# Attention and a gated feed-forward layer on eight cores: weight loads paced, tail weights reordered, mixes in pairs

## What was changed

Loads of weights in the middle were eight issues in a row; they are now spread over about five blocks, each waiting for its block. The last weights are all kept in the four tail buffers, loaded in the order wo, wv, wr, wk; chunk 7's wo and chunk 6's wv no longer use the two buffers of the middle. `X` and `Y` handle two slices between drains. In the last two chunks ScalarE makes the product (1 - mu) * xp, and VectorE only the second step. TensorE waits for weights and operands at the first group of a stage instead of at each. Eight tiles of x are in flight instead of four, TensorE turns each tile as it comes, ScalarE waits for the small constants later, and the first projection weights are loaded after the second tile's statistics.

```diff
+XR = 8
-        if _wc < 0 or (_c == 7 and _name in ("wr", "wk")):
+        if _wc < 0 or _c == 7:
...
-W_TAIL = ("wr", "wk", "wo", "wv")
+W_TAIL = ("wo", "wv", "wr", "wk")
 for _buf, _name in enumerate(W_TAIL):
-    for _wc in (7, 8):
+    for _wc in (6, 7, 8):
...
-        "X": 1.05, "Y": 1.05, "Z": 0.3, "E": 1.1}
+        "X": 1.75, "Y": 1.75, "Z": 0.3, "E": 1.1}
-TR_LAG = 3
+TR_LAG = 5
...
-        return all(at_batch(what) < b for what in needs)
+        return all(at_batch(what) < b - 1 for what in needs)
...
     def run_sync(e):
         for i in range(NT):
-            if i >= 4:
-                e.wait_ge(s_xa, i - 3)
+            if i >= XR:
+                e.wait_ge(s_xa, i - XR + 1)
...
-        def weight_load(n):
+        def weight_load(b, n, k):
+
             name, wc, buf, before = W_SEQ[n]
-            if before is None:
+            if k:
+                e.wait_ge(s_sct, min(2 * b, NU))
+            elif before is None:
...
-            for k in range(CT):
-                e.dma_start(out=wf_sb[buf][:, k * D:(k + 1) * D],
-                            in_=wf_hbm[name][:, k * D:(k + 1) * D]).then_inc(d_wl[buf], 16)
+            e.dma_start(out=wf_sb[buf][:, k * D:(k + 1) * D],
+                        in_=wf_hbm[name][:, k * D:(k + 1) * D]).then_inc(d_wl[buf], 16)
...
-            w_at.setdefault(b, []).append(n)
+            for k in range(CT):
+                w_at.setdefault(b + 3 * k // 4, []).append((n, k))
...
     def run_scalar(e):
         e.wait_ge(s_const, 1)
-        e.wait_ge(d_wc, 64)
+        e.activation(nb_sb[:, 0:1], ceps2_c, AF.Ln, scale=1.0, bias=ceps2_c)
...
         def late_piece(stage, c, k):
+            if stage in "XY":
+                tmp, mu, signal = (0, mur_c, s_tmr) if stage == "X" else (CT, muk_c, s_tmk)
+                if c == 8:
+                    e.wait_ge(s_xr if stage == "X" else s_xk, CT * 8)
+                e.drain()
+                for j in (k, k + 1):
+                    e.activation(tmpl_sb[:, (tmp + j) * 256:(tmp + j) * 256 + 256],
+                                 xnT3[:, j, 15:15 + 256], AF.Copy,
+                                 scale=mu[1][:, j:j + 1]).then_inc(signal, 1)
+                return
...
             for what in PLAN[b]:
+                if what[0] in "XY" and what[1] >= 7:
+                    late_piece(*what)
+            for what in PLAN[b - 1]:
                 if on_act(what):
                     late_piece(*what)
...
         def mixed(dst, mu, c, k, signal):
+            x = [xnT3[:, j, 16:16 + tok(c)] for j in (k, k + 1)]
+            xp = [xnT3[:, j, 15:15 + tok(c)] for j in (k, k + 1)]
+            if c >= 7:
+                which = 0 if mu is mur_c else 1
+                tmp = [tmpl_sb[:, (CT * which + j) * 256:(CT * which + j) * 256 + 256] for j in (k, k + 1)]
+            else:
+                tmp = [buf[:, 0:tok(c)] for buf in tmp_sb]
+                e.drain()
+                for j in range(2):
+                    e.tensor_scalar_mul(tmp[j], xp[j], mu[1][:, k + j:k + j + 1])
+                e.drain()
+            for j in range(2):
+                if c >= 7:
+                    e.wait_ge(s_tmr if which == 0 else s_tmk, CT * (c - 7) + k + j + 1)
+                e.scalar_tensor_tensor(dst[:, (k + j) * 512:(k + j) * 512 + tok(c)], x[j],
+                                       mu[0][:, k + j:k + j + 1], tmp[j], ALU.mult, ALU.add).then_inc(signal, 1)
...
         def turn(ch, c):
             n = ch * CT + c
-            e.wait_ge(s_xa, 4 * (ch + 1))
             if n >= 3:
                 e.wait_ge(s_tev, n - 2)
             for t in range(4):
+                if c == 0:
+                    e.wait_ge(s_xa, 4 * ch + t + 1)
...
-            elif kind != "vb":
+            elif kind in ("o", "r", "k", "v") and not any(rest[1:]):
                 c = rest[0]
                 buf, n = W_OF[("w" + kind, c)]
                 e.wait_ge(d_wl[buf], 16 * CT * n)
...
     def run_gpsimd(e):
-        e.dma_start(out=w1_sb[:, 0:2 * D], in_=w1_h[:, 0:2 * D]).then_inc(d_w1, 16)
-        e.dma_start(out=w1_sb[:, 2 * D:], in_=w1_h[:, 2 * D:]).then_inc(d_w1, 16)
...
+        e.wait_ge(s_stat, 2)
+        e.dma_start(out=w1_sb[:, 0:2 * D], in_=w1_h[:, 0:2 * D]).then_inc(d_w1, 16)
+        e.dma_start(out=w1_sb[:, 2 * D:], in_=w1_h[:, 2 * D:]).then_inc(d_w1, 16)
```

More of the change, by code:

```diff
@@ L268, in pieces @@
             if kind == "o" and t == NTILE[c] - 1 and c < 7:
-                out += [("X", c, k) for k in range(CT)]
+                out += [("X", c, k) for k in range(0, CT, 2)]
         return out
     if kind == "r" and grp[4] < 7 and grp[5:] == (0, 0):
-        return [("Y", grp[4], k) for k in range(CT)] + [("Z", grp[4], 0)]
+        return [("Y", grp[4], k) for k in range(0, CT, 2)] + [("Z", grp[4], 0)]
     if kind == "x" and grp[5] == 3:
         first, then = ("X", "Y") if grp[4] == 7 else ("Y", "X")
-        out = [(first, grp[4], k) for k in range(CT)] + [(then, grp[4], k) for k in range(CT)]
+        out = [(stage, grp[4], k) for stage in (first, then) for k in range(0, CT, 2)]
         return out + [("Z", 7, 0)] if grp[4] == 7 else out
@@ L304, in may_go @@
             return (c == 0 or at_batch(("Z", c - 1, 0)) <= b) and \
-                at_batch(("D", c, NTILE[c] - 1)) + TR_LAG + tok(c) * 7 * (k + 1) // 2048 <= b
+                at_batch(("D", c, NTILE[c] - 1)) + TR_LAG + tok(c) * 7 * (k + 2) // 2048 <= b
         if kind == "Z":
-            return at_batch(("X", c, CT - 1)) <= b and at_batch(("Y", c, CT - 1)) <= b
+            return at_batch(("X", c, CT - 2)) <= b and at_batch(("Y", c, CT - 2)) <= b
         if kind in DELAY:
@@ L323, in group_may_go @@
         elif kind in ("r", "k"):
-            needs = [("X" if kind == "r" else "Y", c, CT - 1)]
+            needs = [("X" if kind == "r" else "Y", c, CT - 2)]
         else:
@@ L361, in plan_pieces @@
                 if tail:
-                    cost = 0.3 if what[0] in ON_ACT else 0.8 if what[0] in "XY" else cost
+                    cost = 0.3 if what[0] in ON_ACT else 1.2 if what[0] in "XY" else cost
                 if what[0] in skipped or room < 0.6 * cost:
@@ L423, in sems @@
         return [sem(f"{name}{i}") for i in range(n)]
-    d_x = sems("d_x", 4)
+    d_x = sems("d_x", XR)
     d_w1 = sem("d_w1")
@@ L486, in build_nc @@
     s_nb4 = sem("s_nb4")
+    s_tmr = sem("s_tmr")
+    s_tmk = sem("s_tmk")
     s_xna = sem("s_xna")
@@ L507, in build_nc @@
     xall_sb = at("xall_sb", NCH * CT * 512, BF16, 49152)
-    x_sb = at("x_sb", 4 * D, F32, 114688)
+    x_sb = at("x_sb", XR * D, F32, 114688)
     xa_sb = at("xa_sb", EB * D, BF16, 180480)
@@ L530, in build_nc @@
     xn_sb = [at("xn0_sb", D, BF16, o6 + 11264), at("xn1_sb", D, BF16, o6 + 14336)]
-    tmp_sb = at("tmp_sb", 512, BF16, o6 + 16384)
+    tmp_sb = [at("tmp0_sb", 512, BF16, o6 + 16384), at("tmp1_sb", 512, BF16, o6 + 13312)]
+    tmpl_sb = at("tmpl_sb", 2 * CT * 256, BF16, 114688)
     rf_sb = at("rf_sb", 80, F32, o6 + 16384)
@@ L631, in run_sync @@
         for i in range(NT):
-            if i >= 4:
-                e.wait_ge(s_xa, i - 3)
-            e.dma_start(out=x_sb[:, (i % 4) * D:(i % 4 + 1) * D],
-                        in_=x_h[i * 128:(i + 1) * 128, :]).then_inc(d_x[i % 4], 16)
+            if i >= XR:
+                e.wait_ge(s_xa, i - XR + 1)
+            e.dma_start(out=x_sb[:, (i % XR) * D:(i % XR + 1) * D],
+                        in_=x_h[i * 128:(i + 1) * 128, :]).then_inc(d_x[i % XR], 16)
         def q_load(i):
@@ L735, in run_sync @@
                 at3_load(at3_at[b])
-            for n in w_at.get(b, ()):
-                weight_load(n)
+            for n, k in w_at.get(b, ()):
+                weight_load(b, n, k)
             if b == NB + 3:
@@ L761, in turned @@
             n = ch * CT + c
+            if n == 0:
+                e.wait_ge(d_wc, 64)
             e.wait_ge(s_tr, n + 1)
@@ L865, in run_scalar @@
             for what in PLAN[b]:
+                if what[0] in "XY" and what[1] >= 7:
+                    late_piece(*what)
+            for what in PLAN[b - 1]:
                 if on_act(what):
                     late_piece(*what)
+        for what in PLAN[-1]:
+            if on_act(what):
+                late_piece(*what)
     def run_vector(e):
@@ L886, in run_vector @@
             if i < NT:
-                e.wait_ge(d_x[i % 4], n_dma(i, 4))
+                e.wait_ge(d_x[i % XR], n_dma(i, XR))
                 st = st_sb[:, 12 * (i % 2):12 * (i % 2) + 12]
@@ L890, in run_vector @@
                     e.bn_stats(st[:, 6 * half:6 * half + 6],
-                               x_sb[:, (i % 4) * D + half * 512:(i % 4) * D + half * 512 + 512])
+                               x_sb[:, (i % XR) * D + half * 512:(i % XR) * D + half * 512 + 512])
                 e.drain()
@@ L899, in run_vector @@
                 e.tensor_scalar(xa_sb[:, (k % EB) * D:(k % EB + 1) * D],
-                                x_sb[:, (k % 4) * D:(k % 4 + 1) * D],
```

(11 more changed lines are left out.)

## The computation

```python
# x: (8, 4096, 1024) float32
def attn(x):                      # 16 heads of 64
    x = layernorm(x) * gamma + beta
    q, k, v = heads(x @ Wq), heads(x @ Wk), heads(x @ Wv)
    w = softmax(q @ k.T / 8)
    return merge(w @ v) @ Wo
def ffn(x):
    xp = shift_by_one_token(x)    # zero ahead of the first
    xr = mu_r * x + (1 - mu_r) * xp
    xk = mu_k * x + (1 - mu_k) * xp
    r = sigmoid(xr @ W_r)
    return r * (square(relu(xk @ W_k)) @ W_v)
x = x + layernorm(attn(layernorm(x)))
x = x + layernorm(ffn(layernorm(x)))
```

## The kernel as it stood

| what | value |
|---|---|
| time, median of 3 runs (lowest to highest) | 2487.31 us (2486.92 to 2493.75) |
| profiled execution: its own time, span of its slowest core | 2497.44 us, 2495.8 us |
| busy share of the span: TensorE, ScalarE, VectorE, GpSimd | 90%, 89%, 52%, 9% |
| exponentials on ScalarE: busy, idle before them | 2089.7 us, 81.7 us |
| granted clock by stretch: 230 to 900 us, 2280 to 2350, 2350 to 2400 | 1.00, 0.86, 0.75 |
| loads of wo, wv in the middle and the tail: median from issue to landing | 6.1 us, 6.2 us |

### One profiled run, no edit

One profiled execution on the slowest core, in us unless ns is written; L12 is line 12 of the kernel. 1 busy time (PEld: TensorE's weight loads), 2 busy tenths in 40 slices (PEclk: granted clock), 3 DMA queues, 4 the chain that ended last, 5 costly groups with the idle time before them and its releaser, 6 DMA issues.

```text
span 2495.8 us, 114799 instructions; the slowest of 8 cores (2476.3 to 2495.8 us)
## 1 busy us (share of the span) xinstructions
PE 2247.6 (90%) x47658; PEld 1300.2 (52%) x47658; DVE 1303.1 (52%) x2473; ACT 2228.3 (89%) x2342; POOL 218.2 (9%) x365
## 2 busy tenths in 40 slices
PE   5999999999999999788899999998999999989565
PEld 2555555555555555444455555555555555545243
DVE  6534444444444444336456566566477467467264
ACT  5799999999999999999998998998999999988222
POOL 1211100000000110001001011010010010010011
PEclk9999999999999999999999999999999999999788
DMA  7854542200001221304025434434344244254633
GB/s 190 219 121 69 70 63 49 66 29 29 27 28 56 68 68 51 90 27 146 11 94 149 106 107 109 120 103 114 99 134 108 76 161 89 77 157 92 186 100 56
DMA packets 149734, 231.82 MB, mean 93 GB/s; under 512 B 43760, under 2 KB 85744, under 8 KB 146032
## 3 DMA queue, kind: packets, MB, share of 16 engines
q1 hardware_dynamic: 122768, 143.70, 20.1%
q0 software_dynamic: 26464, 80.77, 14.6%
HBM read 165.69 MB, written 74.45 MB: 96 GB/s over the span
## 4 chain that ended last, share of the span: by engine, by line
PE 80%; issue 5%; DVE 4%; ACT 4%; DMA 3%; DVEq 2%; SPq 1%; POOL 0%; ACTq 0%; POOLq 0%
PE ps L1300 28%; PE ps L1323 20%; PE ps L1340 20%; PE ps L1346 8%; ACT exp_sb L816 3%; PE ps L1168 1%; PE ps L1179 1%; SPq L692 1%; ACT rt_sb L802 1%; PE ps L1158 1%; DMA xn_h<-xn_sb 1%; DMA x_sb<-x 1%; DVE st_sb L998 1%; DVE os_sb L1113 0%; SPq L685 0%
## 5 line engine op out<-in xcount | busy, mean ns | idle before, releaser
L816 ACT ACTIVATE exp_sb<-ps,bias_cols 128x1024 bf16<-128x1024 f32 x2048 | 2089.7, 1173 | 81.7 <-PE ps L1323 73.0
L1340 PE MATMUL ps<-exp_sb,v_sb 128*32 128x256 bf16 x16384 | 757.5, 277 | 43.6 <-DVE os_sb L1113 20.9
L1323 PE MATMUL ps<-q_sb,k_sb 64*128 64x256 bf16 x8192 | 654.9, 274 | 45.7 <-ACT exp_sb L816 39.2
L1346 PE MATMUL ps<-exp_sb,onesw 128*32 128x256 bf16 x8192 | 586.9, 274 | 7.8 <-issue 7.8
L1323 PEld LDWEIGHTS ps<-q_sb,k_sb 64*128 64x128 bf16 x8192 | 309.3, 94 | 508.6 <-issue 479.9
L1340 PEld LDWEIGHTS ps<-exp_sb,v_sb 128*32 128x32 bf16 x16384 | 347.4, 96 | 271.9 <-issue 265.7
L1113 DVE COPY os_sb<-ps 128x512 f32<-128x512 f32 x128 | 88.4, 691 | 325.2 <-PE ps L1346 323.9
L1123 DVE RECIPROCAL rec_sb<-rec_sb 128x128 f32<-128x128 f32 x256 | 244.0, 953 | 22.1 <-issue 0.9
L1346 PEld LDWEIGHTS ps<-exp_sb,onesw 128*32 128x32 bf16 x8192 | 223.4, 98 | 14.5 <-issue 8.7
L1300 PE MATMUL ps<-xs_sb,w2b_sb 128*32 128x512 bf16 x2560 | 175.3, 380 | 6.7 <-issue 5.2
L1300 PE MATMUL ps<-wf_sb,at_sb 128*32 128x512 bf16 x2048 | 138.2, 385 | 29.2 <-DMA wf_sb<-wo_b 29.0
(11 more groups left out here) (108 smaller groups left out, 1620.2 us busy)
## 6 DMA issues: line engine op xcount, KB each, us to landing
out<-T_sb POOLq DMA_DIRECT2D x64, 512.0 KB, 5.3
wf_sb<-wo_b SPq DMA_DIRECT2D x72, 256.0 KB, 6.1
x_sb<-x SPq DMA_DIRECT2D x32, 512.0 KB, 4.5
xs_sb<-xt_h SPq DMA_DIRECT2D x16, 1024.0 KB, 5.3
x_sb<-x POOLq DMA_DIRECT2D x32, 512.0 KB, 4.5
wf_sb<-wr_b SPq DMA_DIRECT2D x64, 256.0 KB, 5.7
wf_sb<-wk_b SPq DMA_DIRECT2D x64, 256.0 KB, 7.5
wf_sb<-wv_b SPq DMA_DIRECT2D x64, 256.0 KB, 6.2
```

The lines of the kernel that those rows point to most:

```text
L816: e.activation(exp_sb[:, (u % EB) * 1024:(u % EB + 1) * 1024], ps[:, (u % SC) * 1024:(u % SC + 1) * 1024], AF.Exp, bias=bias_cols[:, k:k + ...
L1323: mm = e.matmul(ps[:, o + h * 512 + kt * 256:o + h * 512 + kt * 256 + 256], k_at(p, (2 * (u % 16) + kt) * 128, 128)[64 * h:64 * h + 64, :] ...
L1340: e.matmul(ps[32 * j:32 * j + 32, 6 * 512:6 * 512 + 256], v_at(p, 2 * (u % 16) + kt, j), exp_sb[:, eo:eo + 256], start=(u % 16 == 0 and kt ...
L1346: mm = e.matmul(ps[32 * j:32 * j + 32, 6 * 512 + 256:7 * 512], onesw[:], exp_sb[:, eo:eo + 256], start=False, stop=(u % 16 == 15), tile_po ...
```

## Forecast, written ahead of the run

ScalarE's exponentials were taken to bound the long middle, TensorE both ends; gains of 7 + 7 + 6 + 6 = 26 us, less 4 us for VectorE, took 2487 us to 2465 us, range 2446 to 2481.

## Timing with the edit

Change in run time: -2.8%.

The changed kernel took 2421.16 us (median of 3, 2419.4 to 2546.41); the ratio to before is 0.9723, with a 95% interval of 0.9686 to 0.9759, so about 69 us were gained (66 between the two medians) where 22 had been forecast. The highest of the three is an execution in which one die's clock was granted at 0.92 instead of 0.99; ratios here leave such executions out.

A forecast was written before the change was run, and what follows sets the result against it.

The forecast's parts named there:

- The wait for wo: Tail: TensorE's 29.0 us wait for wo shrinks by only 7 us, output groups starting at 2349 us against 2356.
- The wait for wv: Tail: TensorE's later wait of 6.9 us for wv vanishes whole, booked as 7 us.
- The mixes of the tail: Tail: products moved from VectorE to idle ScalarE save 6 us of 14 waited for xk and xr.
- the 4 us taken off for a loaded VectorE: Tail: 4 us deducted from the summed gain because TensorE is idle less but VectorE is short of time.
- The start: Start: eight tile loads in flight and the later wait for the small constants take out roughly 6 us.
- The middle: Long middle: ScalarE's exponentials bound it and the change adds and removes almost nothing there; booked as zero.
- late mixes: Seven chunks: mixes later than their groups stall TensorE 5 us each, costing 35 us, about 2500 us; chance of slower 0.06.

The follow-up runs named there:

- the mixes alone: Kernel before, only the mixes changed: two per drain, new plan costs and lags, ScalarE's products in the last two chunks; ratio 0.9983 (0.9953 to 1.0014).
- the weights alone: Kernel before, only tail weights changed: order wo, wv, wr, wk, chunk 7's wo and chunk 6's wv from the tail buffers; ratio 0.9835 (0.9788 to 0.9882).

## Afterwards

### Why the prediction was right in direction and wrong in size

The forecast was 22 us of gain, and about 69 were measured. The main cause is how the last weights are loaded: with their second loads dropped and wo brought first, and nothing else changed on the kernel before, the time fell by 41 us (ratio 0.9835), 37 us of them behind the last exponential, and TensorE's waits for weights there fell from 35.9 to 1.5 us. The second cause lies in the long middle, 26 us, where the prediction had none.

**The wait for wo: 7 us forecast of 29, nearly all came.** This step failed. Of the 29.0 us, 1.2 are left. The prediction said that the store of attention results and the load that reads them back stand behind all 32 weight issues, and that the output groups therefore could not start with the first weights. Store and load do stand there, but they belong to the last chunk: the groups that start the tail are chunk 7's, whose results had been fetched before attention ended (in the kernel before the load was issued at 2252.99 us, and the last exponential started at 2314.8). The load seen at 2365.62 us, behind the output groups, was chunk 8's. Nothing but wo was missing. In the changed kernel TensorE starts on it 12 us behind the end of the last exponential, while the issues of wr and wk are still going on. With the second loads of wo and wv dropped but the old order kept, the tail gained 22 us; the order gave 15 more.

**The wait for wv: 6.9 us forecast to vanish, and it did.** TensorE has no such wait in the changed kernel.

**The mixes of the tail: 6 us forecast of the waits for xk and xr.** With the mixes alone the tail was 8 us shorter, and in the full change 7 us beyond what the weights alone gave: the size is about right, but partly by luck. The wait for xk fell from 7.8 to 6.1 us and that for xr rose from 6.3 to 6.6, while the wait for the squared keys fell from 11.2 to 8.0, so most of the gain is not where the prediction put it. Of the 4 us taken off for a loaded VectorE nothing is seen in the tail.

**The start: 6 us forecast, 3.6 came.** TensorE's first turn moved from 24.67 to 10.32 us, but with eight loads at once a tile of x landed 22.20 us after its issue, and most of the head start was waited away. The changes of the start were not run alone.

**The middle: booked as zero, 26 us came.** This step failed too. The prediction read that ScalarE's exponentials bound the middle and that the change adds and removes almost nothing there. But ScalarE's idle time before exponentials, 81.7 us in the profile of before and 73.0 of it waiting for TensorE's scores, was the price of what TensorE waited for, and the change acts on just that. With the weight loads paced and nothing else, the middle was 31 us shorter, and ScalarE's idle time for scores fell from 63 to 38 us by the median core. Three things moved in TensorE there. A burst of eight loads had slowed the store and the transposed load that feed the mixes, VectorE stood still for them, and its copy of the attention bank came late: TensorE's wait for that copy fell by 11 us. Idle time of TensorE for which the profile names no cause, its longer gaps mostly while loads of weights were in flight, fell by 16 us; its reason stays open. And TensorE ran 2 us instead of 17 at half clock, the lower of its two levels, which is by estimate up to 8 us. With TensorE's waits moved to the first group of a stage and nothing else, the middle was 18 us shorter, 15 us of it in TensorE's busy time for the same matmuls; by what mechanism stays open.

**Why the middle gained 26 us and not 31 + 18.** The parts do not add up. The mixes' longer lag also keeps VectorE from standing still for the transposed load (12.7 us before, nothing with the mixes alone), so it cures what pacing has already cured, and it puts the last pair one block ahead of the gates: TensorE then waits 15.6 us for xr. With the lag alone put back from 5 to 3 these waits vanish and the middle is 8 us shorter, most of it with the clock: other waits came in their place, but the time at half clock fell from 17 to 5 us. The prediction had named late mixes as the way to end slower, at 35 us; they were late, at 2.6 us a time for six times. The rest of the overlap was not taken apart. Nor were 8 us that the first 470 blocks gained in the change, where no mixes occur, pacing alone gave nothing and the moved waits alone 2.8.

### What to carry to other kernels

Before booking a wait as only shifted, ask which item of work needs the transfer that stands behind it: the chunk number decides, not the place in the queue. Where an engine that bounds a stretch has idle rows, look at what holds up its feeder: a burst on a queue of another engine can stand two steps ahead of the wait that the profile names, and idle rows without a named cause belong to the account, as does the clock behind a wait. Parts of a change that cure the same wait do not add, and the one that also moves work later turns into a cost; test each alone and then take it out of the whole.

### What the runs showed that was not expected

Paced over about five blocks, the loads of the middle cost TensorE no wait: no row for wo, wv, wr or wk appears among its waits in 1300 to 2270 us. TensorE's clock in the tail follows its waits: before, 2316 to 2356 us, with TensorE busy 10.99 of 40 us, the granted clock was 0.68, and 0.81 in the next 49 us; with the last weights loaded anew and nothing else changed, the first 13 us behind the last exponential had 1.00 and the next 49 had 0.90.

Windows of before (stretch, its length, then busy us and counts of TensorE, its weight loads, VectorE, ScalarE, GpSimd; clock, DMA share, GB/s):

```profile
2316.00:2356.00 40.00, 10.99 (x204) 5.98 (x204) 5.72 (x11) 3.58 (x6) 0.00 (x0) 0.68 0.87 265
2356.00:2405.00 49.00, 35.79 (x528) 17.18 (x528) 26.89 (x63) 11.58 (x16) 7.61 (x12) 0.81 0.42 119
```

and with the last weights alone changed:

```profile
2304.00:2317.00 13.00, 11.40 (x212) 6.20 (x216) 5.73 (x11) 3.58 (x6) 0.00 (x0) 1.00 0.83 198
2317.00:2366.00 49.00, 40.61 (x652) 21.14 (x648) 33.23 (x79) 13.36 (x19) 7.63 (x12) 0.90 0.66 198
```
